# Gated graph network: r's gate summed in PSUM, with ScalarE's copy of the shared product as its opening

### Which function is being tuned?

```
h = relu(layernorm(x))
for _ in range(3):
    a  = adj @ h;  av = concat(a, a)
    z  = sigmoid(av @ w3.T + b3 + h @ u3.T + bu3)
    r  = sigmoid(av @ w4.T + b4 + h @ u3.T + bu3)
    hv = tanh(av @ w5.T + b5 + (r * h) @ u5.T + bu5)
    h  = (1 - z) * h + z * hv
out = x + h
```

### What does the change do?

ScalarE copies each z bank, after u3's product, into the r bank of the same half, and w4's product accumulates onto that copy. VectorE's sum and the tile `shared` are gone; the sigmoid reads the r bank. ScalarE's copies come ahead of its `state_hi` conversions. TensorE waits for the copy of a bank before w4's product of it, and no longer before w3's. In the first slot two extra matmuls write the r banks, and TensorE waits for four split matrices there instead of two before u3.

```diff
@@ ScalarE, slot
+                for c in range(KC):
+                    act.wait_ge(shared_mm, count(q, c))
+                    nc.scalar.activation(r_ps[c][:], z_ps[c][:], ACT.Copy).then_inc(shared_saved, 1)
                 if not last_step:
                     for c in range(KC):
                         act.wait_ge(h_done, count(q - 1, c))
                         nc.scalar.activation(state_hi[back][:, c], h_t[back][:, c], ACT.Copy).then_inc(state_hi_done, 1)
                 for c in range(KC):
-                    act.wait_ge(shared_mm, count(q, c))
-                    nc.scalar.activation(shared[:, c], z_ps[c][:], ACT.Copy).then_inc(shared_saved, 1)
-                for c in range(KC):
-                    act.wait_ge(r_pre_done, count(q, c))
-                    nc.scalar.activation(r_gate[:, c], r_gate[:, c], ACT.Sigmoid,
+                    act.wait_ge(r_mm, count(q, c))
+                    nc.scalar.activation(r_gate[:, c], r_ps[c][:], ACT.Sigmoid,
                                          bias=gate_bias[:, 1, c:c + 1]).then_inc(r_done, 1)
@@ VectorE, slot
-                for c in range(KC):
-                    dve.wait_ge(r_mm, count(q, c))
-                    dve.wait_ge(shared_saved, count(q, c))
-                    nc.vector.tensor_tensor(r_gate[:, c], r_ps[c][:], shared[:, c], ALU.add).then_inc(r_pre_done, 1)
@@ TensorE
+            def mark_written(s):
+
+                for o in range(KC):
+                    pe.matmul(r_ps[o][:], hi["u3"][:, 0, 0:P], state_hi[s][:, 0], start=True, stop=True,
+                              skip_group_check=True)
@@ TensorE, slot
                 if first:
                     pe.wait_ge(mat_lo_set, 1)
                     pe.wait_ge(h0_t_saved, 2)
+                    pe.wait_ge(state_hi_done, 1)
                 else:
                     close_cand(q - 1)
                 aggregate(q, s)
                 if first:
-                    pe.wait_ge(mat_lo_set, 2)
+                    pe.wait_ge(mat_lo_set, 4)
+                    mark_written(s)
...
-                if first:
-                    pe.wait_ge(mat_lo_set, 4)
-                for o in range(KC):
-                    if not first:
-                        pe.wait_ge(r_pre_done, count(q - 1, o))
-                    product(r_ps[o], "w4", o, agg_hi, agg_lo, waits(agg_hi_done, q, o), waits(agg_lo_done, q, o),
-                            True, r_mm)
                 for o in range(KC):
                     pe.wait_ge(shared_saved, count(q, o))
+                    product(r_ps[o], "w4", o, agg_hi, agg_lo, waits(agg_hi_done, q, o), waits(agg_lo_done, q, o),
+                            False, r_mm)
+                for o in range(KC):
                     product(z_ps[o], "w3", o, agg_hi, agg_lo, waits(agg_hi_done, q, o), waits(agg_lo_done, q, o),
                             False, z_mm)
```

More of the change, by code:

```diff
@@ L100, in gated_graph_network @@
         state_lo = per_stream("state_lo", [P, KC, COLS], F32R)
-        shared = sb("shared", [P, KC, COLS])
         z_gate = sb("z_gate", [P, KC, COLS])
@@ L155, in gated_graph_network @@
         z_done = sem("z_done")
-        r_pre_done = sem("r_pre_done")
         r_done = sem("r_done")
```

### Where does the old version spend its time?

One profiled execution on the slowest core, in us unless ns is written; L12 is line 12 of the kernel. 1 busy time (PEld: TensorE's weight loads), 2 busy tenths in 40 slices (PEclk: granted clock), 3 DMA queues, 4 the chain that ended last, 5 costly groups with the idle time before them and its releaser, 6 DMA issues.

```text
span 831.6 us, 11968 instructions
## 1 busy us (share of the span) xinstructions
PE 816.2 (98%) x4072; PEld 682.0 (82%) x4072; DVE 671.3 (81%) x1114; ACT 546.2 (66%) x938; POOL 38.1 (5%) x73
## 2 busy tenths in 40 slices
PE   5999999999999999999999999999999999999997
PEld 4788888888888888888888888888888888888885
DVE  5778788788888888888788887887888788887775
ACT  5667756666576766766676667665776567666653
POOL 1001000020001100011000110001100011000000
PEclk9999999999999999999999999999999999999999
DMA  4252343423533244423434334343343433433213
GB/s 164 58 163 84 102 126 103 149 76 101 151 115 112 76 126 151 126 76 99 129 125 126 101 91 138 114 124 112 103 127 100 133 120 101 126 99 105 76 52 101
DMA packets 71724, 92.73 MB, mean 112 GB/s; under 512 B 6560, under 2 KB 63136, under 8 KB 71712
## 3 DMA queue, kind: packets, MB, share of 16 engines
q1 hardware_dynamic: 71296, 91.78, 36.6%
q10 hardware_dynamic: 416, 0.79, 0.3%
HBM read 51.65 MB, written 40.89 MB: 111 GB/s over the span
## 4 chain that ended last, share of the span: by engine, by line
PE 94%; DVE 2%; DMA 1%; ACT 1%; POOL 0%; SPq 0%; issue 0%; DVEq 0%; POOLq 0%
PE cand_ps L587 11%; PE cand_ps L593 11%; PE cand_ps L589 10%; PE z_ps L587 10%; PE z_ps L593 10%; PE z_ps L589 10%; PE r_ps L593 5%; PE r_ps L587 5%; PE r_ps L589 5%; PE agg_ps L614 5%; PE agg_ps L613 5%; PE agg_ps L617 5%; DMA x_in<-in_x_dram 1%; ACT h_rows L329 1%; DMA h_t<-h_scratch 0%; DVE h_t L464 0%
## 5 line engine op out<-in xcount | busy, mean ns | idle before, releaser
L371 ACT ACTIVATE r_gate<-r_gate,gate_bias 128x512 f32<-128x512 f32 x96 | 68.7, 724 | 107.1 <-DVE r_gate L501 107.1
L501 DVE TENSOR_TENSOR r_gate<-r_ps,shared 128x512 f32<-128x512 f32 x96 | 65.3, 686 | 51.9 <-PE r_ps L593 51.8
L359 ACT ACTIVATE agg_hi<-agg_ps 128x512 fp32r<-128x512 f32 x96 | 57.4, 600 | 67.2 <-PE agg_ps L617 67.2
L613 PE MATMUL agg_ps<-adj_hi,nat_hi 128*128 128x256 f32 x384 | 98.6, 280 | 0.0
L614 PE MATMUL agg_ps<-adj_lo,nat_hi 128*128 128x256 f32 x384 | 98.4, 279 | 0.0
L461 DVE TENSOR_TENSOR cand<-z_gate,cand 128x512 f32<-128x512 f32 x96 | 66.1, 688 | 33.4 <-ACT cand L347 31.4
L347 ACT ACTIVATE cand<-cand_ps,gate_bias 128x512 f32<-128x512 f32 x96 | 64.5, 689 | 38.1 <-PE cand_ps L593 38.1
L368 ACT ACTIVATE shared<-z_ps 128x512 f32<-128x512 f32 x96 | 56.8, 594 | 43.8 <-PE z_ps L593 43.8
L510 DVE TENSOR_TENSOR rh_lo<-r_gate,rh_hi 128x1024 fp32r<-128x1024 f32 x48 | 58.8, 1225 | 24.2 <-ACT rh_hi L375 23.7
L589 PE MATMUL z_ps<-state_hi,u_lo 128*128 128x512 f32 x192 | 76.1, 396 | 0.0
L589 PE MATMUL r_ps<-agg_hi,w_lo 128*128 128x512 f32 x192 | 76.0, 396 | 0.0
(11 more groups left out here) (87 smaller groups left out, 1816.5 us busy)
## 6 DMA issues: line engine op xcount, KB each, us to landing
h_scratch<-h_blocks SPq DMA_DIRECT2D x248, 128.0 KB, 2.4
h_rows<-h_scratch SPq DMA_DIRECT2D x47, 512.0 KB, 3.3
x_in<-in_x_dram SPq DMA_DIRECT2D x16, 512.0 KB, 5.8
x_out<-in_x_dram SPq DMA_DIRECT2D x16, 512.0 KB, 4.4
h_t<-h_scratch SPq DMA_DIRECT2D x15, 512.0 KB, 3.3
out_dram<-x_out SPq DMA_DIRECT2D x15, 512.0 KB, 2.9
rows_w<-in_L_gnn_w_w_dram SPq DMA_DIRECT2D x2, 512.0 KB, 7.1
rows_w<-in_L_gnn_w_w_dram ACTq DMA_DIRECT2D x1, 512.0 KB, 6.0
```

Source lines behind the costliest of these rows:

```text
L371: nc.scalar.activation(r_gate[:, c], r_gate[:, c], ACT.Sigmoid, bias=gate_bias[:, 1, c:c + 1]).then_inc(r_done, 1)
L501: nc.vector.tensor_tensor(r_gate[:, c], r_ps[c][:], shared[:, c], ALU.add).then_inc(r_pre_done, 1)
L613: pe.matmul(dst, nat_hi[s][:, rc, cols_d], hi["adj"][:, c], start=c == 0, stop=False)
```

### How fast was the old version?

| | before |
|---|---|
| median of 3 runs | 833.42 us (833.28 to 833.65) |
| profiled execution, its own time | 833.4 us |
| its span | 831.6 us |
| TensorE busy | 816.2 us (98%) |
| VectorE busy | 671.3 us (81%) |
| ScalarE busy | 546.2 us (66%) |
| granted TensorE clock | 0.998 |
| chain that ended last, TensorE's share | 94% |

### Faster or slower?

Change in run time: +0.47%.

| | before | after |
|---|---|---|
| median of 5 runs | 833.6 us (833.28 to 833.91) | 837.8 us (836.4 to 838.34) |
| profiled execution, its own time | 833.4 us | 838.24 us |
| its span | 831.6 us | 836.4 us |
| TensorE, VectorE, ScalarE busy | 816.2, 671.3, 546.2 us | 817.5, 611.1, 544.6 us |
| granted TensorE clock, mean | 0.998 | 0.995 |

The ratio is 1.0047, with a 95% interval from 1.0036 to 1.0057: the kernel became 4.2 us slower. The five times after are 838.34, 838.24, 837.8, 836.91 and 836.4. The three long ones have a mean granted clock of 0.995, the two short ones 0.997. Of each kernel one execution was traced; for the kernel after it is that of 838.24 us.

The account below looks back on a forecast made before the run. TensorE, busy throughout the steady part, was taken to set the pace. The first slot's 2.8 us less 1.07 absorbed in the second gave 1.7 us more on 833.4: 835.1 us expected, range 833.8 to 836.4.

Parts of the forecast that it names:

- the steady part neither gains nor loses: Steady slots: TensorE busy for the whole of every hundred microseconds, so removing 96 VectorE sums of 0.69 us buys nothing.
- The worry that a copy into PSUM might be dearer: Steady slots: ScalarE's copy, 0.60 us into SBUF, would have to cost 0.4 us more into PSUM to be felt.
- The stall in the first slot and what the second gives back: First slot: w4 waits for ScalarE's copy, w3 2.8 us later; second slot absorbs 1.07 us of it.
- the chain that ends in the second slot's agg_lo: Second slot: TensorE's 1.07 us wait for VectorE's agg_lo, from a chain over a DMA said not to move.
- those two matmuls only take up part of it: First slot: the two marking matmuls, some 0.23 us each, hide in the stall for the copy.
- taking the sums off VectorE buys nothing: Each slot: 96 sums leave r's path, but u5's product waiting for r comes several microseconds after its inputs are ready.
- The reason named for the other side: Second slot and late stages: lighter VectorE makes agg_lo and small waits earlier, about 834.3 us; within 0.2% given 0.41.

### Why was the prediction wrong in size: a clock fall and a pause for program code were not in the sum?

**The measured outcome and its cause.** The change made the kernel 4.2 us slower (833.6 to 837.8 us, ratio 1.0047, 1.0036 to 1.0057). Three things make it up. In the first of the 48 slots TensorE stands idle for 2.2 us, waiting for ScalarE's copy, which stands behind a normalisation (1.8 us net, with what the second slot gives back). In the traced run, and by their times in two more of five, that wait lowers TensorE's granted clock (1.5 us). And VectorE's shorter program moves a pause of 2 us, put down here to the fetching of its next piece of program, from a slot that hid most of it to the tail, where it counts (1.46 us, less 0.24 given back). With the first two copies put ahead of the normalisation, and VectorE's program brought back to its old length by one-column clears in the place of the removed sums, the kernel took 833.1 us, ratio 0.9996 (0.9987 to 1.0005) to the kernel before.

**That the steady part neither gains nor loses: right.** TensorE is busy 100 us in every 100 us of it before and after, a slot takes 16.80 us in both, and 96 sums fewer on VectorE (671 to 611 us busy) bought nothing. The worry that a copy into PSUM might be dearer was empty: 582 ns, against 594 for the copy into SBUF.

**The stall in the first slot and what the second gives back: right, and of the right size.** The forecast was 2.8 us lost and 1.07 absorbed, 1.7 net. Measured: 0.46 for the two matmuls that write the r banks ahead, and 2.38 of waiting, 2.84 in all, and 1.06 back in the second slot, 1.78 net. The stall ends when the copy is done, so those two matmuls only take up part of it, as the forecast had said. One premise did not hold: the forecast took the chain that ends in the second slot's agg_lo as one that does not move, and it came 1.84 us later (41.78 against 39.94). That cost nothing, because TensorE, itself 4.7 us late, asked for it only at 44.77.

**The step that failed first: the stall was priced as idle time alone.** The forecast counted the wait for the copy at its length and nothing behind it. TensorE stood still for 2.23 us, and 1.4 us later its granted clock fell to 0.50 (1.2 instead of 2.4 GHz) for about three microseconds, in which matmuls started every 0.43 us instead of 0.23. The w5 products started another 1.51 us later for it. With eight more matmuls put into the wait, whose results nobody reads, so that TensorE stood still only 0.48 us, the clock stayed at 1.00 in the traced execution, and the kernel took 836.28 us with a spread of 0.17 us, against 837.8 with a spread of 1.9. In the kernel before, TensorE has no wait that long once its first slot has begun, and its granted clock falls only at the very end (0.85 from 825 to 830 us), so no row of it gave this price.

**The step that was missing: what a shorter program does.** The forecast said that taking the sums off VectorE buys nothing, and put what it might cost at nothing as well, without a reason. In the kernel before, VectorE's waits held one line, 2.0 us before a cand product, released by "issue", with one packet on an instruction queue beside it. It cost TensorE 0.24 us in slot 46 (counted from 0, of 48). With 24 sums and their waits fewer in the program (two for each of the twelve slots that are written out; the loop makes 96 of them) the same 2 us pause came ahead of the last sums into x_out, when nothing else was left to do, and the last sums began 1.46 us later after the transposes than before. With one-column clears in the place of the sums, after the same waits, and otherwise the changed kernel, the pause was back in slot 46 and the tail back to 0.55 us; the kernel took 836.72 us, where the three long runs of the changed kernel took 837.8 to 838.3. That the pause is the fetching of program is an inference from the packet and from this move; the profile does not name it. The Trainium skill, "Runtime: NRT & Kernel Launch", section "Instruction fetch mechanics", says that each engine's sequencer gets its next page of program over its own DMA queue, and that the cost is mostly hidden. The packet agrees. As to hiding, two earlier packets of that queue (near 39 and 49.5 us in the kernel before) had no pause of VectorE marked "issue" beside them, and the one here had a pause of 1.96 to 2.2 us in each of the eight traces, of which slot 46 hid all but 0.24 us and the tail, which waited 0.60 us for the transposes in any case, only that much.

**The reason named for the other side: it did not happen.** The forecast said that a lighter VectorE might absorb more of the stall, for 834.3 us. Only 0.24 us came back behind the second slot, in slot 46, and not because VectorE was lighter but because its pause was no longer there.

**The sum as measured**, for the traced executions (831.6 to 836.4 us of span): 0.36 (a later first product, differs between executions) + 0.46 (two matmuls ahead) + 2.38 (waiting for the copy) + 1.51 (slower clock) - 1.06 (second slot) - 0.24 (slot 46) + 1.46 (tail) = 4.9, for 4.8 measured. Without the clock's 1.51 and the first 0.36 it is 3.0, and the shortest run after lies 2.8 above before, at 836.4, the upper end of the forecast's range.

**What stays open.** With both repairs TensorE ended 0.65 us earlier than in the kernel before in the traced execution, and the median was 0.3 us lower, inside its interval; whether that is a gain was not settled. The 0.65 us come from the second slot, where the first state of the second stream arrived 0.71 us earlier (33.34 against 34.05), although its blocks were written 0.59 us later: the spill over the DMA took 3.8 us instead of 5.0. The same shorter spill is why putting the copies first delayed that state by only 0.25 us. Why the spill takes 3.8 us in three of the eight traces and 5.0 to 5.3 in the others was not found; with the longer spill the kernel with both repairs would lie some 0.5 us above the kernel before, an estimate (1.2 us less the 0.7 it is ahead).

### What carries over to other kernels?

When a change adds a wait, look for the one slot where the awaited engine is busy with something else, here the first; a copy that is hidden in 47 slots of 48 can still stall the one in which a normalisation stands ahead of it, and a stall of 2 us on TensorE is to be priced with the slower clock that may follow it. A line of waits released by "issue" beside a packet on an instruction queue is a pause that can move when instructions are taken away or put back, as here from slot 46 to the tail and back, so it belongs in the sum wherever it may land, above all in the tail. And a test that adds a tile should put it behind all others, or its result may be that of another placement: here 823.3 us instead of 836.7.

### What did the runs show of the hardware that was not expected?

A tile of two fp32 columns (8 bytes per partition) allocated ahead of z_gate, agg, rh and cand made the kernel 13.5 us faster than the same tile behind them (823.26 against 836.72 us, and 821.83 with the eight extra matmuls). The matmuls whose moving operand lies in the shifted tiles started every 0.228 us instead of 0.233; a pair of banks took 2.72 to 2.75 us instead of 2.80, in four products of each slot, while the products on state_hi and the aggregate, whose operands did not move, kept 2.80. Instruction counts were the same (11924), and the mean granted clocks of the runs overlap (0.995 to 0.997, and 0.996). This is 1.6% of the time, more than three times the effect of the change under study. The two kernels ran on different chips, on which the kernel before took 833.43 and 833.45 us. What about the address matters, the moving operand's own place or its distance from what other engines use, was not tried.

The removal of the 4 KB per partition of `shared`, which moved the same tiles too, had no such effect: 2.80 us for each product before and after.
